# Attention with selected entries: probabilities turned by DMA as f16 halves instead of by TensorE as f32

## The edit

TensorE no longer turns the probabilities and ScalarE no longer copies them out of PSUM. ScalarE and GpSimd write the scaled probabilities as f16 (high halves), VectorE forms the low halves (`low_probabilities`), and SyncE issues one DMA transpose per head for both (`turn_probabilities`), into one of four buffers. The values are kept as f16 high and low halves as well; VectorE forms the low ones (`values_low`, and once `compressed_values_low`, both from PSUM). The product of probabilities and values is three f16 products for each block, one step later than before. The shift moves from VectorE to ScalarE; what kept it finite (a floor of 0.1 * NEG) becomes two extra columns in the mask of one tile. The guard of the sums gets an accumulating output, and its factor 2 becomes a factor 0.5 where the context is taken out of PSUM. Clearing of unused columns becomes a task of its own on GpSimd, one step earlier.

```diff
@@ -49,9 +51,11 @@
 KEY, QRY = 0, 1
-LAG_EXP, LAG_SEL, LAG_SCALE, LAG_TURN, LAG_PV = 1, 2, 4, 5, 6
-PB, PAIR = 8, 2
+LAG_EXP, LAG_SEL, LAG_SCALE, LAG_PV = 1, 2, 4, 7
+LAG_CLEAR = 3
+PB, PAIR = 6, 2
+LANES, BY_PE = 4, 3
 RMS_EPS, LN_EPS, DEN_MIN = 1e-6, 1e-5, 1e-9
...
-         WOUT: tuple(QT * q + 10 for q in range(QUADS - 1)) + (LAST - 1,)}
+         WOUT: tuple(QT * q + 11 for q in range(QUADS - 1)) + (LAST - 1,)}
...
-        vf = sb("vf", [P, KT, HG, D], F32)
-        YB, SB, FB, RB = 3, 2, 4, 4
+        vhl = sb("vhl", [P, 2, KT, HG, D], F16)
+        YB, SB, FB, RB = 3, 2, 4, 3
...
-        pt = sb("pt", [P, 2, W], F32)
+        phl = sb("phl", [P, LANES, 2 * W], F16)
+        pt = sb("pt", [P, LANES, 2 * W // P, P], F16)
...
         CONTEXT_AFTER = {q * HG + HG - 1: q for q in range(QUADS)}
+        def halves_of(m):
+            t = split_tile(m)[2]
+            local, n = CHUNKS[t] * P, (CHUNKS[t] + 2) * P
+            slot = phl[:, m % LANES, :]
+            return [(slot[:, a:a + local], slot[:, a + local:a + n]) for a in (0, n)]
...
                     lane_in[n % LANES], 16)
+            def turn_probabilities(m):
+                sp.wait_ge(p_low, m + 1)
+                if m >= LANES:
+                    tile_turned(sp, m - LANES)
+                    sp.wait_ge(pv_done, m - LANES + 1)
+                blocks = 2 * (CHUNKS[split_tile(m)[2]] + 2)
+                sp.dma_start_transpose(pt[:, m % LANES, 0:blocks, :],
+                                       phl[:, m % LANES, 0:blocks * P]).then_inc(tile_in[m % LANES], 16)
...
+                if 0 <= m - LAG_SCALE < TILES:
+                    turn_probabilities(m - LAG_SCALE)
...
+            def clear(m):
+                t = split_tile(m)[2]
+                if m >= PB and SEEN[t] < CHUNKS[t] * P:
+                    pool.wait_ge(p_low, m - PB + 1)
+                    pool.memset(prob[:, m % PB, SEEN[t]:CHUNKS[t] * P], 0.0).then_inc(cleared, 1)
             def scale(m):
-                q, g, t, h = split_tile(m)
-                if m >= PB and SEEN[t] < CHUNKS[t] * P:
-                    pool.wait_ge(turned, m - PB + 1)
-                    pool.memset(prob[:, m % PB, SEEN[t]:CHUNKS[t] * P], 0.0)
                 pool.wait_ge(sel_done, m // PAIR + 1)
+                if m >= LANES:
+                    tile_turned(pool, m - LANES)
                 by_itself(pool)
-                pool.tensor_scalar(prob[:, m % PB, C:W], prob[:, m % PB, C:W], rden[:, m % PB, 1:2], 1.0,
+                pool.tensor_scalar(halves_of(m)[0][1], prob[:, m % PB, C:W], rden[:, m % PB, 1:2], 1.0,
                                    ALU.mult, ALU.mult).then_inc(p_ready, 1)
             def base(t):
...
-                act.activation(vf[:, j, :, :].rearrange("p h d -> p (h d)"), bank_of(VAL, n)[:, :],
-                               ACT.Copy).then_inc(v_done, 1)
+                act.activation(vhl[:, 0, j, :, :].rearrange("p h d -> p (h d)"), bank_of(VAL, n)[:, :],
+                               ACT.Copy).then_inc(v_high, 1)
...
+            def shift(m):
+                (q, _, _, h), i = split_tile(m), m % 2
+                act.wait_ge(locmax_done, m + 1)
+                if h == 0:
+                    act.wait_ge(q_negated, q + 1)
+                act.activation(nm[:, i, :], st[:, i, 0:9:8], ACT.Copy,
+                               scale=nrq[:, q % QB, h:h + 1]).then_inc(max_done, 1)
             def exps(m):
                 (q, g, t, h), i = split_tile(m), m % 2
                 ns = sparse_cols(t)
...
+                if m >= PB:
+                    act.wait_ge(p_low, m - PB + 1)
                 act.activation(prob[:, m % PB, C:W], sloc[:, i, :], EXP, bias=nm[:, i, 1:2],
                                scale=rq[:, q % QB, h:h + 1], accum_out=den[:, h, 1:2]).then_inc(exp_done, 1)
...
                 act.wait_ge(sel_done, m // PAIR + 1)
-                act.activation(prob[:, m % PB, 0:ns], prob[:, m % PB, 0:ns], ACT.Copy,
+                if m >= PB and ns < CHUNKS[t] * P:
+                    act.wait_ge(cleared, clears_to(m))
+                if m >= LANES:
+                    tile_turned(act, m - LANES)
+                act.activation(halves_of(m)[0][0], prob[:, m % PB, 0:CHUNKS[t] * P], ACT.Copy,
                                scale=rden[:, m % PB, 0:1]).then_inc(psc_ready, 1)
...
-            def turned_rows(m):
-                i = m % 2
-                act.wait_ge(turned, m + 1)
-                if m >= 2:
-                    act.wait_ge(pv_done, m - 1)
-                cols = (CHUNKS[split_tile(m)[2]] + 2) * P
-                act.activation(pt[:, i, 0:cols], T[:, 0:cols], ACT.Copy).then_inc(pt_ready, 1)
...
+                dve.scalar_tensor_tensor(ctx_f[:, q % 2, :, :], X[q % 2][:, :].rearrange("p (h s) -> p h s", h=HG), 0.5,
+                                         per_head(bvh[:, g * HG:g * HG + HG]), ALU.mult, ALU.add).then_inc(ctx_done, 1)
...
+                if m >= 2:
+                    dve.wait_ge(exp_done, 2 * m - 2)
                 dve.wait_ge(top8_done, m + 1)
                 by_itself(dve)
                 dve.match_replace(marked[:, i, 0:ns], st[:, i, 0:TOPK], SC[i][:, 0:ns], PICKED).then_inc(marked_done, 1)
-            def shift(m):
-                (q, _, _, h), i = split_tile(m), m % 2
-                dve.wait_ge(locmax_done, m + 1)
-                dve.tensor_scalar(nm[:, i, :], st[:, i, 0:9:8], 0.1 * NEG, nrq[:, q % QB, h:h + 1], ALU.max,
-                                  ALU.mult).then_inc(max_done, 1)
             def pick(m):
...
+            def low_probabilities(m):
+                t = split_tile(m)[2]
+                (hs, hl), (ls, ll) = halves_of(m)
+                dve.wait_ge(psc_ready, m + 1)
+                by_itself(dve)
+                dve.scalar_tensor_tensor(ls, prob[:, m % PB, 0:CHUNKS[t] * P], rden[:, m % PB, 0:1], hs,
+                                         ALU.mult, ALU.subtract)
+                dve.wait_ge(p_ready, m + 1)
+                by_itself(dve)
+                dve.scalar_tensor_tensor(ll, prob[:, m % PB, C:W], rden[:, m % PB, 1:2], hl,
+                                         ALU.mult, ALU.subtract).then_inc(p_low, 1)
+            def values_low(n):
+                j = n % KT
+                dve.wait_ge(v_high, n + 1)
+                dve.tensor_tensor(vhl[:, 1, j, :, :].rearrange("p h d -> p (h d)"), bank_of(VAL, n)[:, :],
+                                  vhl[:, 0, j, :, :].rearrange("p h d -> p (h d)"), ALU.subtract).then_inc(v_done, 1)
             def guard(m):
                 a = m % HG + 1 - PAIR
                 dve.wait_ge(exp_done, 2 * m + 2)
                 both = den[:, a:a + PAIR, :].rearrange("p h n -> p (h n)")
-                dve.tensor_scalar(both, both, DEN_MIN, 2.0, ALU.max, ALU.mult).then_inc(den_done, 1)
+                dve.tensor_scalar(both, both, DEN_MIN, 0.0, ALU.max, ALU.add, accum_out=spare[:, 0:1]).then_inc(den_done, 1)
...
                 if new:
-                    shift(m)
                     pick(m)
+                if 0 <= m - LAG_SCALE < TILES:
+                    low_probabilities(m - LAG_SCALE)
                 if m == 0:
                     sum_squares(4)
...
+                    elif kind == VAL:
+                        values_low(n)
...
+                seen_to = MS[t + 1] - FLOOR[t]
+                pe.matmul(SC[i][:, CUT[t]:ns], identb[:, :], mask_s[:, MS[t]:seen_to], start=False, stop=not FLOOR[t])
+                if FLOOR[t]:
+                    pe.matmul(SC[i][:, ns:ns + FLOOR[t]], identb[:, :], mask_s[:, seen_to:MS[t + 1]], start=False, stop=True)
                 keys = slice(t * P, t * P + 2 * P)
                 split_product(SC[i][:, C:W], qs, (khl[:, 0, h, keys], khl[:, 1, h, keys]), True, True).then_inc(scores_done, 1)
-            def turn(m):
-                h = m % HG
-                pe.wait_ge(p_ready, m + 1)
-                pe.wait_ge(psc_ready, m + 1)
-                if m >= 1:
-                    pe.wait_ge(pt_ready, m)
-                blocks = [*range(CHUNKS[split_tile(m)[2]]), C // P, C // P + 1]
-                for n, b in enumerate(blocks):
-                    ins = pe.matmul(T[:, n * P:n * P + P], prob[:, m % PB, b * P:b * P + P], ident, start=(n == 0),
-                                    stop=(n == len(blocks) - 1), is_transpose=True)
-                ins.then_inc(turned, 1)
             def values(m):
-                (q, g, t, h), i = split_tile(m), m % 2
-                pe.wait_ge(pt_ready, m + 1)
+                (q, g, t, h) = split_tile(m)
+                tile_turned(pe, m)
                 if h == 0:
                     pe.wait_ge(v_done, k_count(g, t + 1))
                 if m == 0:
...
                     pe.wait_ge(ctx_done, q - 1)
-                jobs = [cvf[:, n, :] for n in range(CHUNKS[t])] + [vf[:, t, h, :], vf[:, t + 1, h, :]]
+                jobs = [cvhl[:, :, n, :] for n in range(CHUNKS[t])] + [vhl[:, :, t, h, :], vhl[:, :, t + 1, h, :]]
+                ps = pt[:, m % LANES, :, :]
```

(82 more changed lines are left out.)

## What the kernel has to compute

```python
# x: (4, 1024, 256); xn = layernorm(x); 16 heads of 128
q  = rope(rmsnorm(xn @ Wq + bq, qn_w))            # per head
lk = rope(rmsnorm(xn @ Wlk + blk, kn_w)); lv = xn @ Wlv + blv
entries = sum over 4 rows of softmax(xn @ Wcmp + bcmp) * xn      # 256 entries
ck = rope(rmsnorm(entries @ Wk + bk, kn_w)); cv = entries @ Wv + bv
sc = where(causal, q @ ck.T / sqrt(128), -1e30)
tv, ti = top_k(sc, 8)                             # the 8 best entries of a query
pw = exp(tv - max(tv)) * (tv > -1e30 / 2); pw /= max(sum(pw), 1e-9)
ctx_sparse = sum_k pw[k] * cv[ti[k]]
pl = softmax(where(window of 128 rows, q @ lk.T / sqrt(128), -1e30))
s  = ((ctx_sparse + pl @ lv) * 0.5) @ Wo + bo
hidden = fwht(silu(xn @ W1.T) * (xn @ W3.T)); g = silu(hidden @ W2.T)
out = x + s * g
```

## Baseline

| | |
|---|---|
| time, median of 3 runs | 335.62 us (335.58 to 336.26) |
| profiled execution: time, span of the slowest core | 335.77 us, 333.9 us |
| busy: TensorE, VectorE, ScalarE, GpSimd | 299.2, 243.7, 236.7, 212.6 us |
| the same from 80 to 280 us | 192.2, 170.0, 165.8, 154.9 us |
| the same from 280 to 334 us | 44.9, 22.7, 29.2, 11.8 us |
| granted TensorE clock, 80 to 280 us and 280 to 334 us | 0.99, 1.00 |
| chain that ended last: TensorE, ScalarE, VectorE | 64%, 16%, 10% of the span |
| of it values, turn (TensorE), copy `pt` (ScalarE) | 14%, 6%, 4% |
| mean busy share of the DMA engines, 80 to 280 us | 0.33 |

### Profiler output for the unedited kernel

The page is one execution under the profiler, slowest core; times in us unless marked ns, Lnnn a source line. Parts: engine busy times, 40 slices in busy tenths (PEclk is TensorE's granted clock), DMA queues, the critical chain, the costliest instruction groups (busy, mean ns, idle before and its releaser), DMA issues.

```text
span 333.9 us, 6546 instructions; the slowest of 8 cores (328.4 to 333.9 us)
## 1 busy us (share of the span) xinstructions
PE 299.2 (90%) x1978; PEld 233.1 (70%) x1978; DVE 243.7 (73%) x752; ACT 236.7 (71%) x674; POOL 212.6 (64%) x271
## 2 busy tenths in 40 slices
PE   8298978868999999999998987999999999899974
PEld 7287855445778787877676765577777888778753
DVE  0878445789997869698999998958788686644521
ACT  1254636499997979797987679579879496867730
POOL 4237533998987546759799999977885633602320
PEclk9699899999999999999999999799999999999999
DMA  6995251222453441126522412404231111120000
GB/s 154 299 323 190 65 206 46 55 72 66 126 97 63 33 95 33 32 65 201 157 54 52 109 31 60 117 15 46 53 65 31 35 31 33 31 49 1 17 18 16
DMA packets 41411, 27.07 MB, mean 81 GB/s; under 512 B 35456, under 2 KB 37632, under 8 KB 40864
## 3 DMA queue, kind: packets, MB, share of 16 engines
q1 hardware_dynamic: 41376, 26.66, 32.5%
HBM read 17.47 MB, written 0.52 MB: 54 GB/s over the span
## 4 chain that ended last, share of the span: by engine, by line
PE 64%; ACT 16%; DVE 10%; issue 5%; DMA 2%; POOL 2%; DVEq 0%; ACTq 0%; POOLq 0%
PE proj L1157 14%; PE context L1242 14%; PE proj L1367 9%; PE score L1157 6%; PE turn L1225 6%; PE proj L1346 5%; ACT pt L719 4%; PE proj L1357 4%; DMA wof<-x 2%; ACT prob L667 2%; ACT prob L670 2%; ACT sq L615 2%; ACT rhl L660 1%; DVE y L865 1%; ACT prob L677 1%
## 5 line engine op out<-in xcount | busy, mean ns | idle before, releaser
L489 POOL TENSOR_TENSOR rot<-y,tabc 128x512 f32<-128x512 f32 x36 | 46.6, 1295 | 48.5 <-issue 31.9
L719 ACT ACTIVATE pt<-turn 128x512 f32<-128x512 f32 (+1 forms) x64 | 34.2, 534 | 38.3 <-PE turn L1225 37.8
L514 POOL TENSOR_SCALAR prob<-prob,rden 128x256 f32<-128x256 f32 x64 | 34.2, 536 | 35.2 <-DVE rden L940 35.2
L1242 PEld LDWEIGHTS context<-pt,cvf 128*128 128x128 f32 x192 | 29.2, 191 | 21.7 <-ACT pt L719 18.1
L1242 PE MATMUL context<-pt,cvf 128*128 128x128 f32 x192 | 35.2, 293 | 7.7 <-ACT pt L719 6.8
L1242 PE MATMUL context<-pt,vf 128*128 128x128 f32 x256 | 39.5, 277 | 0.0
L667 ACT ACTIVATE prob<-sloc,nm,rq 128x256 f32<-128x256 f32 x64 | 37.8, 590 | 0.8 <-DVE nm L921 0.7
L878 DVE TENSOR_TENSOR rhl<-rot,rhl 128x512 f16<-128x512 f32 x33 | 31.2, 944 | 9.8 <-ACT rhl L660 9.7
L1225 PE MATMUL turn<-cs,prob 128*128 128x128 f32 x224 | 35.0, 273 | 0.4 <-POOL prob L514 0.4
L1157 PE MATMUL proj<-wch,xnh 128*128 128x512 f16 x80 | 30.6, 383 | 4.6 <-POOL wcl L474 3.5
L1242 PEld LDWEIGHTS context<-pt,vf 128*128 128x128 f32 x256 | 34.2, 194 | 0.0
(11 more groups left out here) (143 smaller groups left out, 777.9 us busy)
## 6 DMA issues: line engine op xcount, KB each, us to landing
wst<-wqkv SPq DMA_DIRECT2D x12, 512.0 KB, 4.2
qkb_in<-qkb SPq DMA_DIRECT2D x8, 256.0 KB, 3.9
wof<-wo SPq DMA_DIRECT2D x1, 2048.0 KB, 7.6
stage<-w1t SPq DMA_DIRECT2D x1, 1024.0 KB, 13.6
stage<-w3t SPq DMA_DIRECT2D x1, 1024.0 KB, 15.7
stage<-w2t SPq DMA_DIRECT2D x1, 1024.0 KB, 7.2
wof<-x SPq DMA_DIRECT2D x1, 640.0 KB, 7.6
w2f<-tables SPq DMA_DIRECT2D x1, 528.0 KB, 11.3
```

The lines of the kernel that those rows point to most:

```text
L489: pool.tensor_tensor(to, of, over_heads(tabc[:, tab, :]), ALU.mult).then_inc(rot_parts, 1)
L514: pool.tensor_scalar(prob[:, m % PB, C:W], prob[:, m % PB, C:W], rden[:, m % PB, 1:2], 1.0, ALU.mult, ALU.mult).then_inc(p_ready, 1)
L719: act.activation(pt[:, i, 0:cols], T[:, 0:cols], ACT.Copy).then_inc(pt_ready, 1)
L1242: ins = pe.matmul(X[q % 2][:, h * P:h * P + P], v, pt[:, i, cols], start=(n == 0), stop=(n == len(jobs) - 1))
```

## A guess before measuring

TensorE sets the pace before, and VectorE takes over as the limit in the middle. 335.6 us less 6 in the middle, less 9 at the end, gave 320.5; predicted 321 us, range 309 to 336.

## Measured

Slower: a run takes 10.1% more time than it did.

The kernel became slower: 369.01 us (median of 4 runs, 368.67 to 370.17) against 335.91 us for the kernel before in the same comparison, a ratio of 1.101 with a 95% interval of 1.098 to 1.103.

A forecast was written before the change was run, and what follows sets the result against it.

The forecast's parts named there:

- TensorE sets the pace before and would gain 30 us or more: From 80 to 280 us TensorE, busy 192 of 200 us, sets the pace; without transposes it would gain 30 us or more.
- VectorE takes over as the limit: In the middle, 80 to 280 us, VectorE becomes the limit, its busy time going from 170 to about 192 or 185 us.
- The size of the low halves, 0.83 us a head: VectorE's low halves in the middle: 448 columns a head on average, priced from 952 ns for 512, 42 us in all.
- VectorE at 185 to 192 us of work: VectorE's middle work for 50 heads: about 192 us at full price, about 185 if part of the 952 ns is contention.
- the stretch of 200 us: The middle, 80 to 280 us, where the change acts; with a few us of waits it becomes about 194 us.
- the case in which VectorE pays 192 us and keeps its waits: Strongest opposite case: VectorE keeps 30 us of waits, middle 20 us longer, 9 back at the end: 346 us; slower had 0.19.
- the DMA transposes fit: The transposes, two in some steps, still fit into steps of about 4 us; DMA takes 3.1 us to landing.
- the last heads give back 9 us: From 280 us on, 0.85 us a head leaves TensorE's serial chain, 11 us over some 13 heads, less about 2.

## Looking back

### Why the prediction was wrong

The forecast was 321 us, faster than the 336 us before, and the kernel took 369.0. The main cause is VectorE: the low halves of the probabilities, two more operations a head, took 84.4 us of its time, and it became the engine that the others wait for, busy 302 of 367 us. With these operations left out the changed kernel took 338.5 us, 30 of the 33 us less; added alone to the kernel before, they took it from 335.55 to 377.65 us.

- That TensorE sets the pace before and would gain 30 us or more: right in kind. Its turns (35.0 us) are gone and its f16 products took 63.4 us in place of 74.7. About 11 us of it reached the end in one run: without the low halves and with the output projection one step later the kernel took 324.3 us.
- That VectorE takes over as the limit: right. That it could hold the work: wrong, as the next two steps show.
- The size of the low halves, 0.83 us a head: wrong, they took 1.32. The price was scaled by columns from the f16 subtraction of the rotated heads, 952 ns for 512 columns. But without a GpSimd instruction beside it the new operation takes 0.48 us for 256 columns and 0.34 for 128, so 0.89 us a head for two of them already, and the wait for GpSimd comes once for each instruction, not by the column: beside one it took 0.92 us for 256 columns. With the second operand read from PSUM, which ends these waits, it took 0.474 us on average and 0.48 at the most, VectorE's busy time fell by 30.7 us, and the kernel took 351.5 to 357.0 us.
- The step that failed: that VectorE at 185 to 192 us of work, instead of 170, would fill its waits and end the stretch of 200 us in about 194. From 80 to 310 us, 48 heads where before there had been 50 in 200 us, it was busy 208.0 of 230 us: 4.33 us of work a head where the forecast had 3.84 at the most (192 us for 50). The low halves more than explain this excess: in this stretch they took 67.5 us, 1.41 a head in place of 0.83. And it stood idle for 22 us, 11.5 of them waiting for GpSimd's scaled half, which stood in GpSimd's order behind its rotations. The forecast had named the case in which VectorE pays 192 us and keeps its waits, at 346 us; that was 23 us too low, with the same price of the low halves in it.
- Not foreseen: when TensorE is no longer the slowest, its order matters. It came early to the output projection and stood there until VectorE had taken the context out (39.5 us from 80 to 310 us), held the next scores back behind it, and ran these matmuls at 512 ns in place of 384, with a granted clock of 0.90 over the span in place of 0.98. With the output projection issued one step later the kernel took 359.6 us, 9.4 less.
- That the DMA transposes fit: right. They landed in 2.9 us, and with all 64 left out the kernel still took 366.0 us.
- That the last heads give back 9 us: half right. From VectorE's search in the 49th head to the end it took 75.2 us in place of 79.7, 4.5 less. With the low halves left out that stretch took 75.1 us, with the output projection one step later 74.5, with both 69.6: either of the two alone was enough to keep the rest of the gain away. With the transposes left out it took 74.4 us, so the DMA way was not what kept it.

The parts don't add up exactly, as each hides behind another: 30.5 us for the low halves alone, 9.4 for the late projection alone, 44.7 for both. Two other parts of the change were not tried by themselves: one buffer less for the rotated heads (from 80 to 310 us GpSimd waited 33.5 us for VectorE to free one, and the rotations behind such waits were what its scaling came after, all six times that VectorE waited for the scaled half), and the shift on ScalarE. The old kernel became slower by 42 us without either, so the loss doesn't need them; what they add to it is open.

### What to carry to other kernels

Price work that is moved to an engine by that engine's work per unit of the loop, before and after (here 3.40 and 4.33 us a head against a step of 4.0), and not by what leaves the old limit. Price a short operation by its own form: a fixed part for each instruction (here 0.34 us for 128 columns, and 0.48, not 0.68, for 256), and, for a VectorE operation with two SBUF operands, what GpSimd runs beside it, once for each instruction; if an operand can lie in PSUM, that part goes (0.474 us in place of 0.748 on average here). And after a relief of the leading engine look at its order: a wait that it used to reach late now comes early and holds what stands behind it.

### What the runs showed of the hardware

A VectorE operation with two SBUF operands waited out a whole GpSimd instruction, up to 2.57 us for one that takes 0.48 us alone; with one operand in PSUM it took 0.473 us beside a GpSimd instruction and 0.470 without. It works both ways: GpSimd's own scaling of 256 columns rose from 536 to 629 ns on average, and was back at 556 with that operand in PSUM. The guard of the sums, a VectorE operation on four columns, had varied from 145 to 1220 ns in the kernel before; with an accumulating output it took 129 to 145 ns, plus 78 for reading the accumulator. The Trainium skill says (SBUF — State Buffer, "SBUF: two separate sides") that VectorE operations in a two-port mode take the shared ports too; that the accumulating form keeps the operation out of that mode would explain the last numbers, but no run here takes it alone.

The granted TensorE clock fell when TensorE stood idle, and the matmuls behind the stand were slower. TensorE ran nothing for 5.28 us up to 166.0 us; the granted clock was 1.00 from 161 to 164 us, 0.64 from 164 to 166, 0.50 (1.2 GHz, the lower level) from 166 to 170 while it worked again, and 1.00 from 172 to 174. A 128x256 f32 matmul of the output projection took 379 ns at the least and 767 at the most in the kernel after, 379 to 483 before.
